# Layer norm and feature table of a graph layer made block by block inside the preceding attention loop

**Trace summary.** How to read it: one execution, slowest core, us unless ns; L and a number is a source line. 1 busy time by engine, 2 the same in 40 slices (tenths; PEclk the granted TensorE clock), 3 DMA queues, 4 the chain that set the end, 5 groups by cost and what they waited for, 6 DMA issues and landing times.

```text
span 3328.8 us, 64929 instructions
## 1 busy us (share of the span) xinstructions
PE 2704.9 (81%) x18251; PEld 2281.1 (69%) x18252; DVE 1714.4 (52%) x3646; ACT 1140.9 (34%) x2717; POOL 2230.9 (67%) x2209
## 2 busy tenths in 40 slices
PE   6878788888788759999777787887778787589996
PEld 2667666776667648988566666766666666579885
DVE  6666666666666654333414555555555555632113
ACT  3433333333333351000444444344444443320003
POOL 3777777777777717777027777777777777077771
PEclk8988998889998979999879989799998989689998
DMA  5455455555455536777045444344444444177772
GB/s 140 132 148 154 149 148 148 155 149 148 148 154 149 147 90 189 214 211 208 12 117 133 116 114 117 107 116 116 114 117 115 117 116 109 42 200 213 208 205 75
DMA packets 429185, 462.59 MB, mean 139 GB/s; under 512 B 52956, under 2 KB 357302, under 8 KB 429110
## 3 DMA queue, kind: packets, MB, share of 16 engines
q1 hardware_dynamic: 347334, 262.74, 27.8%
q0 software_dynamic: 69888, 143.27, 17.4%
q10 hardware_dynamic: 11888, 55.64, 4.4%
HBM read 385.80 MB, written 75.65 MB: 139 GB/s over the span
## 4 chain that ended last, share of the span: by engine, by line
POOL 18%; PE 13%; issue 12%; DMA 5%; DVE 2%; ACT 2%; DVEq 0%; POOLq 0%; ACTq 0%; SPq 0%
POOL HT L887 12%; POOL G L887 3%; POOL G L843 2%; DMA G<-table,IDX 2%; PE PS L2210 2%; PE PS L2211 2%; PE PS L2212 2%; DMA HT<-table,IDX 2%; PE PS L2415 1%; PE PS L2197 1%; PE PS L2379 1%; PE PS L2382 1%; PE PS L2390 1%; PE PS L2269 1%; ACT H L946 1%
## 5 line engine op out<-in xcount | busy, mean ns | idle before, releaser
L822 POOL DMA_INDIRECT G<-table,IDX x832 | 847.5, 1019 | 286.6 <-issue 255.6
L887 POOL DMA_INDIRECT HT<-table,IDX x624 | 635.7, 1019 | 214.7 <-issue 200.0
L843 POOL DMA_INDIRECT G<-table,IDX x520 | 520.7, 1001 | 315.0 <-issue 297.7
L2135 PE MATMUL PS<-EL 128*128 128x196 bf16 x2176 | 431.1, 361 | 113.7 <-DVE EL L1652 113.2
L2210 PE MATMUL PS<-HT,EL 128*128 128x256 bf16 x1666 | 454.9, 273 | 0.2
L2211 PE MATMUL PS<-HT,H 128*128 128x256 bf16 x1666 | 454.9, 273 | 0.0
L2212 PE MATMUL PS<-HT,H 128*128 128x256 bf16 x1666 | 454.8, 273 | 0.0
L2103 PE MATMUL PS<-OH,MSG 128*128 128x128 f32 x1664 | 373.5, 310 | 99.2 <-issue 51.4
L2135 PEld LDWEIGHTS PS<-EL 128*128 x2176 | 299.9, 145 | 202.7 <-issue 170.2
L1040 ACT CAST HT<-PS 128x392 bf16<-128x392 f32 x544 | 264.5, 486 | 456.4 <-PE PS L2135 450.2
L2379 PE MATMUL PS<-OH,EA 128*128 128x512 f32 x416 | 268.2, 732 | 187.4 <-DMA HT<-table,IDX 133.9
(11 more groups left out here) (232 smaller groups left out, 4639.7 us busy)
## 6 DMA issues: line engine op xcount, KB each, us to landing
HT<-counts SPq DMA_DIRECT2D x238, 448.0 KB
counts<-HT ACTq DMA_DIRECT2D x68, 784.0 KB, 3.8
EA<-dst_line SPq DMA_DIRECT2D x208, 256.0 KB
EA<-in_edge_attr_dram SPq DMA_DIRECT2D x207, 256.0 KB
G<-table,IDX POOLq DMA_INDIRECT x1560
EA<-hl_table SPq DMA_DIRECT2D x208, 64.0 KB
table<-H SPq DMA_DIRECT2D x39, 256.0 KB, 2.3
HT<-table,IDX POOLq DMA_INDIRECT x624
```

What stands on the lines that cost most here:

```text
L822: nc.gpsimd.indirect_dma_start(G[:, slot, :], None, (table[0], table[2])[n], bass.IndirectOffsetOnAxis(IDX[:, slot:slot + 1], 0)).then_inc ...
L843: nc.gpsimd.indirect_dma_start(G[:, slot, :], None, which, bass.IndirectOffsetOnAxis(IDX[:, slot:slot + 1], 0)).then_inc(s_gathb[q], 16)
L887: nc.gpsimd.indirect_dma_start(ring(s)[:, k, :], None, table[2], bass.IndirectOffsetOnAxis(IDX[:, at:at + 1], 0)).then_inc(s_gath[s % RING ...
L2135: last = nc.tensor.matmul(to, rows_here, KEY[:, pair % 4, :, 2 * w + k], start=k == 0, stop=k == 1)
```

**Timings so far.**

| what | value |
|---|---|
| time, median of 3 | 3337.64 us |
| the profiled execution's own time | 3330.53 us |
| its span in the profile | 3328.8 us |
| mean granted TensorE clock | 0.905 of full speed |
| busy: PE (TensorE matmul) | 2704.9 us, 81% |
| busy: PEld (its weight loads) | 2281.1 us, 69% |
| busy: DVE (VectorE) | 1714.4 us, 52% |
| busy: ACT (ScalarE) | 1140.9 us, 34% |
| busy: POOL (GpSimd) | 2230.9 us, 67% |

**Computes.**

```python
edge_index = jnp.stack([src, dst])
h = jnp.maximum(_layernorm(x, axis=-1), 0.0)
x = x + _L0_gnn_ref(h, edge_index, edge_attr_128, ...)
h = jnp.maximum(_layernorm(x, axis=-1), 0.0)
x = x + _L1_gnn_ref(h, edge_index, ...)
h = jnp.maximum(_layernorm(x, axis=-1), 0.0)
x = x + _L2_gnn_ref(h, edge_index, weight_l, weight_r, att, bias)
h = jnp.maximum(_layernorm(x, axis=-1), 0.0)
x = x + _L3_gnn_ref(h, edge_index, W_gcn, b_gcn, W_ln)

# layer 2 (attention, 4 heads of 32)
x_i, x_j = h_l[tgt], h_r[src]
e = jnp.sum(leaky_relu(x_i + x_j, 0.2) * att, axis=-1)
alpha = softmax of e over the edges of each tgt
out = segment_sum(x_j * alpha[..., None], tgt) + bias
# layer 3 (GCN)
h = x @ W
agg = segment_sum(h[src] * (dinv[src] * dinv[dst])[:, None], dst)
out = relu(relu(agg + b) @ W_ln.T + x)
```

**Patch.** Inside the fused loop, when the sorted destinations can no longer touch a block (18 + 4b groups have been summed for block b), ScalarE copies the block's sums out of ACC with the bias added (a per-partition bias, as ACC is transposed), TensorE transposes them, VectorE adds them to X and makes mean and variance, ScalarE the root, VectorE the scales, ScalarE the rows of H, in steps 1, 2, 3, 4 and 5 after the last add, one block every 4 groups; SyncE stores a chunk of the table once every 16 groups. The last block's steps lie behind the last group. The stage between the loop and layer 3's linear stage is gone from this path; so is the addition of the bias row to X in the loop. Some buffers move (the softmax's rows leave H, which the loop now fills; the logits use one PSUM bank instead of two), the first 3 turns of 16 steps are written out instead of 1, and four small operations ahead of the layers extend the flag that chooses the fused path by a test that the destinations are sorted so far ahead.

```diff
--- before
+++ after
@@ -116,6 +116,9 @@
...
     PADL = 2 * P
+    READY = 18
+    PEELED = 3
+    assert READY + (NBP - CB - 1) * RING < GROUPS
...
@@ -246,7 +249,7 @@
...
         ring = lambda slot: G[:, slot * GT:(slot + 1) * GT, :] if slot < RING else ringed[:, (slot - RING) * GT:(slot - RING + 1) * GT, :]
-        spot = flat(H)
+        spot = el_flat[:, (TURN * GT + 2) * HEADS:]
...
@@ -254,13 +257,15 @@
...
         SHARES = spot[:, at4:at4 + P]
-        AL = spot[:, at4 + P:at4 + 3 * P].rearrange("p (two t h) -> p two t h", two=2, h=HEADS)
-        full_tile = spot[:, at4 + 3 * P:at4 + 3 * P + TG]
+        assert (TURN * GT + 2) * HEADS + at4 + P <= T * HEADS
+        AL = EA[:, 3 * GT:3 * GT + 2, :].rearrange("p two (t h) -> p two t h", h=HEADS)
+        SUMS = EA[:, 3 * GT + 2:4 * GT, :]
+        full_tile = flat(H)[:, 2 * TG * P:2 * TG * P + TG]
...
         assert E % P > 1 and 2 * TG < RING * GT and 2 * TG <= NBP
-        B01, B02, B11, B3, GAM, BET, E1, ATT = range(8)
+        B01, B02, B11, B3, GAM, BET, E1, ATT, B2 = range(9)
...
@@ -326,8 +331,8 @@
...
         s_crt = s_aad = sem("chain_ends_transposed_or_group_sums_added")
-        s_ci = sem("carries_ready")
-        s_cit = sem("carries_transposed")
+        s_ci = s_held = sem("carries_ready_or_sums_held")
+        s_cit = s_turned = sem("carries_or_sums_transposed")
...
@@ -463,19 +468,20 @@
...
-        def steps(eng, body, final, starts=lambda i: None, peel=0):
-
-            here = starts(0)
-            for s in range(TURN):
-                body(0, s, here)
-            with eng.Fori(1, LOOPS - peel) as i:
+        def steps(eng, body, final, starts=lambda i: None, last=0, first=PEELED):
+
+            def fixed(i):
+                here = starts(i)
+                for s in range(min(TURN, final - i * TURN)):
+                    body(i, s, here)
+            for i in range(first):
+                fixed(i)
+            with eng.Fori(first, LOOPS - last) as i:
...
                     body(i, s, here)
-            for i in range(LOOPS - peel, LOOPS + 1):
-                here = starts(i)
-                for s in range(min(TURN, final - i * TURN)):
-                    body(i, s, here)
+            for i in range(LOOPS - last, -(-final // TURN)):
+                fixed(i)
...
@@ -487,6 +493,16 @@
...
             return b if not isinstance(i, int) or 0 <= b < BATCHES else None
+
+        def block_at(i, s, offset):
+
+            if (s - offset) % RING:
+                return None
+            b = i * (TURN // RING) + (s - offset) // RING
+            return b if not isinstance(i, int) or 0 <= b < NBP else None
+
+        LAST_ADD = READY - 1 + LAG + 1
+        HELD, TURNED, ROOTED, SCALED, ROWED, STORED = (LAST_ADD + n for n in (1, 2, 3, 4, 5, 9 + 12))
...
@@ -580,13 +596,13 @@
...
+            def store_chunk(n, count, c):
+                view = table[n].rearrange("(b p) f -> p b f", p=P)
+                sp.wait_ge(s_h, c + (CHUNKS * count + 1))
+                sp.dma_start(view[:, bass.ds(c * CB, CB), :], nodes(H, c)).then_inc(s_tab, 16)
+
             def store_table(n, count):
-                view = table[n].rearrange("(b p) f -> p b f", p=P)
-
-                def one(c, _):
-                    sp.wait_ge(s_h, c + (CHUNKS * count + 1))
-                    sp.dma_start(view[:, bass.ds(c * CB, CB), :], nodes(H, c)).then_inc(s_tab, 16)
-                chunks(sp, one)
+                chunks(sp, lambda c, _: store_chunk(n, count, c))
...
@@ -710,16 +726,26 @@
...
                 def load_step(i, s, starts):
-                    load_window(i, s, starts)
-                    load_dst_row(i, s)
+                    if within(i, s, 0):
+                        load_window(i, s, starts)
+                        load_dst_row(i, s)
...
                         load_lines(b, (s - 4) // BATCH % 2)
-                steps(sp, load_step, GROUPS, lambda i: group_starts(mybir.EngineType.SP, i * TURN, TURN) if not isinstance(i, int) or i < LOOPS else None)
-            either(sp, lambda grouped: fused_loads() if grouped else attention_loads())
-
-
-            store_table(3, 3)
+                    if (s - STORED) % TURN == 0:
+                        c = i + (s - STORED) // TURN
+                        if not isinstance(i, int) or 0 <= c < CHUNKS:
+                            store_chunk(3, 3, c)
+                steps(sp, load_step, TURN * (CHUNKS - 1) + STORED + 1,
+                      lambda i: group_starts(mybir.EngineType.SP, i * TURN, TURN) if not isinstance(i, int) or i < LOOPS else None, first=4)
+
+            def layer2_loads(grouped):
+                if grouped:
+                    fused_loads()
+                else:
+                    attention_loads()
+                    store_table(3, 3)
+            either(sp, layer2_loads)
...
@@ -886,7 +912,7 @@
...
                         ring(s)[:, k, :], None, table[2], bass.IndirectOffsetOnAxis(IDX[:, at:at + 1], 0)).then_inc(s_gath[s % RING], 16)
-            either(pool, lambda grouped: steps(pool, gather_step, GROUPS) if grouped else unfused())
+            either(pool, lambda grouped: steps(pool, gather_step, GROUPS, first=1) if grouped else unfused())
...
@@ -1173,10 +1199,9 @@
...
                 if within(i, s, 1):
-                    par = (s - 1) % 2
...
                     at = (s - 1) % TURN
-                    here = PS[:, 4 + par, 0:GT * HEADS].rearrange("p (k h) -> p k h", h=HEADS)
+                    here = PS[:, 4, 0:GT * HEADS].rearrange("p (k h) -> p k h", h=HEADS)
...
@@ -1193,13 +1218,35 @@
...
                     nc.scalar.copy(AL[:, par], PS[:, 7, 0:P].rearrange("p (t h) -> p t h", h=HEADS)).then_inc(s_sharec, 1)
+                b = block_at(i, s, HELD)
+                if b is not None:
+                    par = (s - HELD) // RING % 2
+                    if within(i, s, HELD - READY + 1):
+                        act.wait_ge(s_aad, i * TURN + (s - HELD + READY))
+                    else:
+                        act.wait_ge(s_aad, GROUPS)
+                    if not isinstance(b, int) or b >= 2:
+                        act.wait_ge(s_turned, b - 1)
+                    nc.scalar.activation(SUMS[:, par, :], ACC[:, bass.ds(b * P, P)], ACT.Identity, bias=cols[:, B2:B2 + 1]).then_inc(s_held, 1)
+                b = block_at(i, s, ROOTED)
+                if b is not None:
+                    act.wait_ge(s_var, b + (3 * UNITS + 1))
+                    nc.scalar.activation(SD[:, bass.ds(b, 1)], MVS[:, bass.ds(b, 1), 1], ACT.Sqrt, bias=consts[:, 0:1]).then_inc(s_sd, 1)
+                b = block_at(i, s, ROWED)
+                if b is not None:
+                    act.wait_ge(s_ln, b + (3 * UNITS + 1))
+                    last = nc.scalar.activation(
+                        H[:, bass.ds(b, 1), :].rearrange("p a f -> p (a f)"), X[:, bass.ds(b, 1), :].rearrange("p a f -> p (a f)"),
+                        ACT.Relu, bias=NM3[:, bass.ds(b, 1)], scale=RS3[:, bass.ds(b, 1)])
+                    if (s - ROWED) // RING % CB == CB - 1:
+                        last.then_inc(s_h, 1)
...
                 membership(0, 0)
-                steps(act, fused_step, GROUPS + LAG, peel=1)
+                steps(act, fused_step, RING * (NBP - 1) + ROWED + 1, last=1)
...
@@ -1238,9 +1285,14 @@
...
                                    PS[:, n % 2, 0:w * P].rearrange("p (g h j) -> p g h j", g=w, h=HEADS)).then_inc(s_alc, 1)
-            either(act, lambda grouped: fused() if grouped else unfused())
-
-            norm_rows(3)
+            def layer2(grouped):
+                if grouped:
+                    fused()
+                else:
+                    unfused()
+                    norm_rows(3)
+            either(act, layer2)
+
...
@@ -1503,6 +1555,11 @@
...
             chain.one(nc.vector.tensor_tensor(small[0:1, 1:2], small[0:1, 1:2], small[0:1, 3:4], ALU.max))
+            early = spread[:, 0:NBP - CB]
+            chain.one(nc.vector.scalar_tensor_tensor(early, iota_row[0:1, 0:NBP - CB], float(P), GWIN[:, READY:GROUPS:RING], ALU.mult, ALU.subtract))
+            chain.one(nc.vector.tensor_reduce(small[0:1, 2:3], early, AX.X, ALU.max))
+            chain.one(nc.vector.tensor_scalar(small[0:1, 2:3], small[0:1, 2:3], 0.5 - P, None, ALU.is_gt))
+            chain.one(nc.vector.tensor_tensor(small[0:1, 1:2], small[0:1, 1:2], small[0:1, 2:3], ALU.max))
...
@@ -1878,6 +1935,7 @@
...
             slices = Chain(dve, s_scan)
+            blocksteps = Chain(dve, s_sstep)
...
@@ -1904,8 +1962,31 @@
...
                     nc.vector.tensor_tensor(w, w, PS[:, a % 2, 0:P], ALU.add).then_inc(s_aad, 1)
-                if within(i, s, 0) and s % RING == 0:
-                    add_bias_block(1, i * (TURN // RING) + s // RING)
+                b = block_at(i, s, TURNED)
+                if b is not None:
+                    xb = X[:, bass.ds(b, 1), :]
+                    blocksteps.at(b, 2)
+                    dve.wait_ge(s_turned, b + 1)
```

(76 more changed lines are left out.)

**Predicted.** The prediction took GpSimd's indirect DMAs to bound the fused loop. Its terms, -28 us (norm) + 4 (drain) + 7 (loop), gave -17 us, a little under 3321 us; it predicted 3320 us, range 3303 to 3342.

**Effect.** The edit saved 0.66% of the run time.

The changed kernel takes 3312.64 us (median of 7 runs, 3310.83 to 3325.12) against 3337.64 us of the kernel before on the same chips (7 runs, 3326.16 to 3347.34); ratio 0.9934 with a 95% interval of 0.9913 to 0.9955. By the ratio it is faster by about 22 us, 0.4 to 0.9%; the medians are 25 us apart.

What follows compares the result with a forecast made beforehand.

Steps and rivals of the forecast that it cites:

- The loop is bound by GpSimd's indirect DMAs, so work added to it hides: Fused loop: indirect DMAs take 1021 ns each, VectorE and ScalarE are less than half busy, so added work is mostly hidden.
- 41 us behind the last sum become about 13: Stretch from last sum to casts: only four blocks' norm remains, 3 to 3.5 us each; 28 us won.
- The drain behind the last gather grows by about 4 us: Drain: VectorE is busy 17.33 of 20 us, and four blocks' additions, scales and statistics add about 4 us.
- 7 us given back in the loop: Loop: 7 us allowed for up to 52 table loads of 1.28 us, slower gathers beside VectorE work, and 13 stores.
- The way to a slower kernel: Loop: waits and table loads exceed the ring's slack, 52 blocks cost GpSimd about 1 us each, some 3365 us; slower: 0.12.

**Why the prediction was right.**

The main cause: layer 3's norm stood alone between the last sum of layer 2 and the casts that open layer 3, 41.2 us long, and only the last blocks' part of it is left there, 12.4 us. That is 28.8 us off the path that sets the end. With the norm put back behind the loop (and the bias row added to X in the loop again) and every other part of the change kept, the kernel took 3332.5 us against 3331.4 us of the kernel before (ratio 0.9999, interval 0.9985 to 1.0013), with 41.2 us in that stretch again. With the change it takes 0.9934 of the time before (0.9913 to 0.9955) and 0.9944 (0.9926 to 0.9962) in a second comparison, 22 and 19 us.

The forecast was 17 to 18 us faster, 3320 us. Its mechanism held, and several of its sizes did not. By its steps:

- **The loop is bound by GpSimd's indirect DMAs, so work added to it hides.** It held in the main. VectorE's busy time in the loop grew from 601 to 649 us and ScalarE's from 460 to 547 us. With the same kernel run a second time the loop took 1085.8 us, against 1086.1 us before the change; with the block work of 44 of the 52 blocks left out it took 1088.4 us, and the whole kernel 3306.7 us against 3309.2 us with it, intervals overlapping. But the equal length was in part luck: in the second trace GpSimd's DMAs were 12.2 us shorter than before the change, where the forecast allowed for slower ones, and its waits for sums and indices 13.5 us longer. GpSimd's DMAs were shorter also with the 44 blocks' work left out (820.9 against 829.9 us), and as long as before with the norm put back behind the loop (830.1 us).
- **41 us behind the last sum become about 13, as four blocks at 3 to 3.5 us each remain.** The sum was right, 12.4 us in one trace and 12.6 us in another, but by two errors that offset each other: the rows of five blocks, not four, were written behind the last sum, and they follow each other at 2.3 to 2.5 us, not 3 to 3.5. ScalarE takes the next block's sums right behind a block's root, before that block's rows, so the blocks overlap.
- **The drain behind the last gather grows by about 4 us.** It grew by about 6: 41.1 and 41.9 us with the norm behind the loop, 46.4 to 48.3 us in the four traces with the block work in it. VectorE has 33.4 us of work in it against 28.4 us, and that difference of 5 us has nearly the size of the growth; TensorE's waits there for the masks that VectorE makes were 12.6 and 13.8 us, against 4.2 and 6.4 us with the norm behind the loop. No run took VectorE's part out alone, so this cause is argued. Neither leaving out the table loads (47.9 us) nor leaving out the earlier blocks (46.4 us) shortened it, as the blocks that fall into the drain stayed.
- **7 us given back in the loop, for table loads, more VectorE work beside the gathers and the stores.** Going by the medians this term was too large. The table loads came as foreseen, 45 in the loop at 1283 ns each, as ScalarE takes the root of one block and the exponential of the softmax in turn. With a plain addition in place of the root the loads were gone and ScalarE had 53 us less to do, but the kernel took 3306.4 us against 3309.2 us, not told apart. What is left of the term is a remainder: 28.8 us off the norm less some 6 us in the drain are 23 us, and 22 and 19 us were measured, so it came to 1 to 4 us, within the scatter of the runs. That, against the drain's 2 us more than foreseen, is why the gain came out at 19 to 22 us instead of 17.
- **The way to a slower kernel, each block costing GpSimd 1 us as its next gather waits for a later sum,** did not come about. GpSimd's waits for the sums did grow, from 14.0 us to 34.1 and 23.8 us in the changed kernel's two traces. But they were 31.8 us with most of the block work left out. Two accounts of them stand, and no run separates them. They rank roughly like the granted clock of TensorE in the loop: 8.9 to 16.9 us at 0.90 to 0.91 of full speed, 23.8 and 31.8 us at 0.89, 34.1 us at 0.87; a group's sums by TensorE have to end before the gather 16 groups behind it may start, and a slower TensorE ends them later. And a GpSimd whose DMAs take less time reaches that point earlier and waits longer for the same sum. Whether the change itself shifts the clock in the loop is open: the two traces with the norm behind the loop had 0.90 and 0.91, the four with the changed order 0.87 to 0.91. Over whole executions it does not show: the median clock was 0.899 in 23 runs of the kernel before and 0.8985 in 12 of the changed one.

On the table loads the Trainium skill, page "ScalarE activation tables: per-element evaluation and per-set limits", section "What a function is on this engine", says that two functions in different sets are one load of 1283 ns apart; the traces agree, 1283 ns for each of 45. The page "ScalarE: Activation LUTs" of the Trainium skill, section "What ACT_TABLE_LOAD costs", adds a drain of about 1380 ns to every switch. The first trace of the changed kernel shows no such gap: ScalarE's idle time just before the 45 loads in the loop adds up to 0.8 us. A piece of its timeline tells the same (start, us, line, operation):

```profile
2829.48 0.16 ACT L1209 COPY EL<-PS 128x16 f32<-128x16 f32 x1
2829.66 1.28 ACT L1213 ACT_TABLE_LOAD   x1
2830.95 0.53 ACT L1213 ACTIVATE EL<-EL 128x384 f32<-128x384 f32 x1
```

The load starts 0.02 us behind the copy's end, and the exponential 0.01 us behind the load's. Here a switch cost the 1283 ns of its load.

One trace would have misled. The first pair of profiles differs by 5.6 us in span, not 22: the profiled execution of the changed kernel was 12.5 us above its kernel's median, with its loop at a lower clock and 10 us longer than in the second trace, and that of the kernel before was 7.1 us below its own. The norm and the drain read nearly the same in every trace with the same work in them; the loop's length, 1075 to 1096 us, did not.

**What to carry to other kernels.**

A stage that runs alone between two loops can be taken off the path, all but its last pieces, if each piece depends only on data that the loop finishes in order: start the piece as soon as its input is complete, and only the last pieces' chain remains (here about 2.5 us per block, five blocks, 12.4 of 41.2 us). Put it on engines that the loop leaves idle, and count what the loop's own drain will pay, as VectorE has work there too (here about 6 us). Before pricing what such a move costs inside a long loop, take a second trace of the same kernel: here the same loop differed by 10 us between two executions. And read the bounding engine's busy time and waits apart, since an unchanged loop can be a gain and a loss of some 12 us each.

**What was not expected of the hardware.**

- The granted clock of TensorE over the same 1.1 ms loop of the same program was 0.87 of full speed in one execution and 0.89 in the next, and the loop took 1096.2 and 1085.8 us. Time follows it from execution to execution: of the 23 runs of the kernel before, the eight with a mean clock of at most 0.897 took 3331.0 to 3340.8 us and the three with 0.906 or more 3320.35 to 3331.25 us.
- GpSimd's indirect DMAs in the loop were busy for 829.9 and 830.1 us in the two kernels that add the bias row to X there, and for 817.7 to 823.0 us in the four that do not. The first two have 52 more VectorE additions of 0.28 us with both inputs in SBUF; the additions that replace them in the changed kernel read one input from PSUM. The Trainium skill, page "GPSIMD Engine Reference", section "8. Key points", names contention between GpSimd and VectorE instructions with two SBUF inputs; the traces agree in direction, with 7 to 12 us less where those additions are gone. No run changed the bias addition alone, so this is argued, not shown.
